# Attention and mixture-of-experts block on one core: head-by-head first loads, paired row maxima in the lead, and odd gaps for the jobs that ScalarE reads first

## The chip, the cores and the metric

The kernel runs on one core of a Trainium2 chip. The metric is device time in microseconds (us) of one execution. A core has TensorE (PE in the profile, its weight loads PEld), VectorE (DVE), ScalarE (ACT), GpSimd (POOL) and SyncE (SP, which here only starts transfers). Each takes its own instructions in order; between engines there are only semaphores. The TensorE clock is granted at one of two levels, 1.2 or 2.4 GHz; the profile shows it as a share of the higher.

## The reference, cut to what matters

```python
x = layernorm(x)                                    # 4 x 1024 tokens of 128
q, k, v = low-rank projections of x, 8 heads of 16, with biases
out = softmax(q k^T / 4) v                          # per head, 1024 x 1024
z = layernorm(x) * ln_w + ln_b
top = argmax(z @ router_w);  score = sigmoid(max(z @ router_w))   # 8 experts
routed = for the one expert of a token: (silu(z*score @ gate) * (z*score @ up)) @ down
shared = (silu(z @ sh_gate) * (z @ sh_up)) @ sh_down
result = x_in + attention + x + routed + shared     # residuals as in the two blocks
```

## The kernel before, in words

The 4096 tokens are 8 chunks of 512 (two for each of 4 batch items). Queries and keys are split into three bf16 parts (high, middle, low) and stored in DRAM (split_scr, line 106); a group is one batch item and four heads, and its parts are loaded into QS and KS by twelve transfers of 128 KB (load_piece, line 257). Eight groups are worked through.

**Three stages.** The prologue (lines 703 to 727 on DVE, 568 to 590 on ACT, 911 to 932 on PE) normalises chunks 0 and 1, projects them, splits them, stores the parts and loads group 0. Then one loop over gaps n runs on every engine: n = -48 to -1 is the lead, n = 0 to 511 the main stage. In each gap PE writes one block of scores (128 queries by 512 keys, block_of_scores, line 934) of which DVE only takes the row maximum (row_max, line 729). 32 blocks are a half of a group; the 48 blocks of the lead are ahead because the maxima of a half are needed before its exponentials. In the lead each block is also written a second time into another bank (line 948), which nobody reads.

**A cycle of the main stage** is four gaps, v = n // 4: PE writes transposed scores of one key tile for two heads in gap 0 and for two in gap 1 (scores, line 1015), ACT takes the exponentials in gaps 0 and 2 (exp, line 598), and PE multiplies by the values in gaps 2 and 3 (values, line 1028). The negated maxima ride along as extra rows of QS.

**Jobs.** Everything else is a list of 184 jobs, each in one gap, all through PSUM bank 7: PE writes the job at the end of the gap (write_job, line 958) once the job before has been read (misc_read), and ACT (read_job, line 607) and DVE (line 834) read it. Kinds: z (transposed normalised rows), nm (maxima, line 1003), out (transposed attention output), x, q, k, v (later chunks), gate, up, down (shared expert), tile and gu (39 tiles of routed rows: down projection and transpose; gate and up), rank (routing). NEED (line 46) says how many gaps a job keeps for itself, place (line 53) puts it in the first free gap from n on.

Orders that matter below: in an even gap ACT issues the exponential before the job's read; DVE handles the job of gap n after the maximum of gap n + 1; a block may be written once the block two before it has had its maximum taken (line 941). POOL takes its steps in the order of its own loop (line 479): finalize of the maxima, scale_rows for the tiles (line 435), normalisation, splits and residuals of later chunks, and the scatter and gather of rows. SP (lines 317 to 355) starts nm copies, group pieces, weights and rows.

Of the kernel before, what the change touches and what calls it, by code (L numbers as in the profile page):

```python
# [5 lines left out]
def build_kernel(nc, x, UqT, Vq, bq, UkT, Vk, bk, UvT, Vv, bv, ln_w, ln_b, router_w,  # L6
# [7 lines left out]
    P = 128  # L14
    B, S, D = x.shape
# [25 lines left out]
    LEAD = 48  # L41
    ZROWS = 7
# [3 lines left out]
    NEED = {"tile": 2, "gu": 3, "gate": 3, "up": 2, "down": 2, "out": 2, "rank": 2, "q": 2, "k": 2, "x": 1, "v": 1, "z": 2, "nm": 1}  # L46
# [44 lines left out]
    XN_AT = {AT["x", c] - 8: c for c in range(2, NCH)}  # L91
    PIECE_AT = {}
# [20 lines left out]
    with ctx:  # L113
# [3 lines left out]
        def sem(name):  # L117
# [12 lines left out]
        ZSRC = U1[:, 3072:3072 + ZROWS * ROW]  # L130
# [43 lines left out]
        ST = sb("ST", [P, 2, TC, 6])  # L174
        MV = sb("MV", [P, NCH, TC, 2])
        RSTD = sb("RSTD", [P, NCH, 2, TC])
        NEG = sb("NEG", [P, NCH, TC])
        NHALF = sb("NHALF", [P, 2 * TC])
# [27 lines left out]
        f_in, w_in, w2_in, consts, route_consts = sem("f_in"), sem("w_in"), sem("w2_in"), sem("consts"), sem("route_consts")  # L206
        fac_bd, wqkv_ps, wqkv_ready, vst_zero = sem("fac_bd"), sem("wqkv_ps"), sem("wqkv_ready"), sem("vst_zero")
        var_done, rstd_done, z_ready = sem("var_done"), sem("rstd_done"), sem("z_ready")
        pool_steps, dve_steps, route_steps = sem("pool_steps"), sem("dve_steps"), sem("route_steps")
        xn_done, z_done, res_done = sem("xn_done"), sem("z_done"), sem("res_done")  # L210
# [4 lines left out]
            "crest_done", "cmid_done", "parts_done", "parts_out"))  # L215
        group_in = [sem(f"group_in{s}") for s in range(NBUF)]
# [16 lines left out]
        N_F, N_W, N_W2 = 6, 8, 3  # L233
        N_GROUP = 2 * NSLOT

# [20 lines left out]

        def load_piece(queue, g, piece):
# [9 lines left out]
        def _(sp):  # L267
            for c in range(NCH):
                t = slice(c * TC, (c + 1) * TC)
                if c == 2:  # L270
                    sp.wait_ge(f_in, 16 * N_F)
                sp.dma_start(RES[:, t, :], x_t[:, t, :]).then_inc(x_in[c], 16)
            sp.wait_ge(consts, 1)
# [3 lines left out]
            def store_parts(c, k, done):  # L277
                sp.dma_start(split_scr[k, :, :, c * CH:(c + 1) * CH].rearrange("a p n -> p a n"),
                             PARTS[c if c < 2 else 0][:, k]).then_inc(done, 16)

            for c in range(2):
                for k in range(2):
                    sp.wait_ge(low_done, 2 * c + k + 1)
                    store_parts(c, k, pre_out)
            sp.wait_ge(pre_out, 16 * 4)
            for piece in range(0, N_GROUP, 2):
                load_piece(sp, 0, piece)
            sp.wait_ge(group_in[0], 16 * N_GROUP)
            sp.wait_ge(consts, 2)
            rows = slot_x.rearrange("(p a) d -> p a d", p=P)  # L290
            whole = NS // ZROWS * ZROWS
            sp.dma_start(rows[:, 0:whole, :].rearrange("p (n a) d -> p n (a d)", a=ZROWS),
                         ZSRC.unsqueeze(1).to_broadcast([P, NS // ZROWS, ZROWS * ROW])).then_inc(zero_out, 16)
            sp.dma_start(rows[:, whole:NS, :].rearrange("p a d -> p (a d)"),
                         ZSRC[:, 0:(NS - whole) * ROW]).then_inc(zero_out, 16)
            for piece in range(N_GROUP):
                load_piece(sp, 1, piece)
            sp.dma_start(SHGU[:, 0:I], sh_gate).then_inc(w2_in, 16)
            sp.dma_start(SHGU[:, I:2 * I], sh_up).then_inc(w2_in, 16)
            sp.dma_start(SHD[:, :, :], sh_down.rearrange("(c p) d -> p c d", p=P)).then_inc(w2_in, 16)  # L300

# [15 lines left out]
            for n in range(-LEAD, NGAP + 1):  # L317
# [7 lines left out]
                if kind == "gu" and k + 2 < NS:  # L325
                    sp.wait_ge(xe_done, k + 1)
                    load_rows(k + 2)
                    sp.wait_ge(misc_ps, IX["gu", k] + 1)
                    load_gate_up(k + 2)
# [10 lines left out]
                if n == AT["tile", 0] - 8:  # L340
                    sp.wait_ge(scat_out, 16 * NT)
                    load_rows(0)
                    load_rows(1)
                if n in PARTS_AT:
# [22 lines left out]
        def _(pool):  # L367
# [3 lines left out]
            nc.gpsimd.memset(IDF[:, :], 0.0)  # L371
            nc.gpsimd.memset(NHALF[:, :], -0.5)
            nc.gpsimd.memset(IDB[:, :], 0.0)
            o.done(nc.gpsimd.memset(ONE[:, :], 1.0))
            for m in (IDF, IDB):
                nc.gpsimd.affine_select(out=m[:, :], in_=m[:, :], compare_op=ALU.not_equal, fill=1.0,
                                        base=0, pattern=[[-1, P]], channel_multiplier=1)
            nc.gpsimd.affine_select(out=TRI[:, :], in_=ONE[:, :], compare_op=ALU.is_gt, fill=0.0,
                                    base=0, pattern=[[1, P]], channel_multiplier=-1)
            nc.gpsimd.memset(ZER[:, :], 0.0)  # L380
            nc.gpsimd.memset(ZSRC, 0.0).then_inc(consts, 1)

            for m, heads, rows in ((BLK, HG, R), (HEAD, H, DH)):
# [3 lines left out]
                                        pattern=[[rows, heads]], channel_multiplier=-1).then_inc(consts, 1)  # L387

# [15 lines left out]
            def residual(c):  # L404
                t = slice(c * TC, (c + 1) * TC)
                pool.wait_ge(xn_done, c + 1)
                pool.wait_ge(z_done, c + 1)
# [55 lines left out]
            second_root(0)  # L463
            second_root(1)
            for c in range(2, NCH):
                if c == 4:
                    o.done(nc.gpsimd.memset(VST[:, :, :, :, :, :], 0.0))
                    nc.gpsimd.memset(VST[:, :, :, :, :, DH:DH + 1], 1.0).then_inc(vst_zero, 1)
                pool.wait_ge(var_done, c + 1)
                second_root(c)  # L470
# [8 lines left out]
            for n in range(-LEAD, NGAP + 3):  # L479
# [6 lines left out]
                if n == AT["tile", 0] - 3:  # L486
                    pool.wait_ge(w_in, 16 * N_W)
                    scale_rows(0)
                if kind == "gu" and k + 1 < NS:
                    scale_rows(k + 1)  # L490
                if n in (-12, -8):
                    residual((n + 12) // 4)
                if n in XN_AT:
# [6 lines left out]
                    residual(c)  # L500
# [29 lines left out]
        def _(act):  # L530
# [3 lines left out]
            for k, t in enumerate((bq, bk)):  # L534
                act.dma_start(BQK[:, k:k + 1], t.rearrange("h (d o) -> (h d) o", o=1)).then_inc(w_in, 16)
            for k, t in enumerate((ln_w, ln_b)):
                act.dma_start(LNC[:, k:k + 1], t.rearrange("(d o) -> d o", o=1)).then_inc(w_in, 16)
            act.dma_start(RW[:, :], router_w).then_inc(w_in, 16)
            act.dma_start(BVR[:, :], bv.rearrange("h d -> (h d)").partition_broadcast(P)).then_inc(w_in, 16)
            for k, t in enumerate((ln_w, ln_b)):  # L540
                act.dma_start(LNR[:, k, :], t.partition_broadcast(P)).then_inc(w_in, 16)
            act.wait_ge(consts, 2)
            nc.scalar.activation(REC[:, 0, 0:1], ZER[:, 0:1], ACT.Exp)
# [37 lines left out]
            normalize_twice(0)  # L581
            act.wait_ge(pre_out, 16 * 4)
            for piece in range(1, N_GROUP, 2):
                load_piece(act, 0, piece)
            for c in range(1, NCH):
                normalize_twice(c)
            act.wait_ge(vst_zero, 1)
            for c in range(2):
                act.wait_ge(v_ps, c + 1)
                place_values(c, c).then_inc(v_ev, 1)  # L590

# [15 lines left out]
            def read_job(kind, k):  # L607
# [5 lines left out]
                if kind in ("q", "k"):  # L613
                    i = 0 if kind == "q" else 1
                    if i == 0:
                        if k == 2:
                            act.wait_ge(pre_out, 16 * 4)
# [8 lines left out]
                if kind == "z":  # L626
                    nc.scalar.activation(XFT[:, k * CH:(k + 1) * CH], bank, ACT.Identity, bias=LNC[:, 1:2],
# [22 lines left out]
            for n in range(-LEAD, NGAP + 1):  # L650
                v, gap = divmod(n, 4)
                if n == 0:
                    act.wait_ge(pre_out, 16 * 4)
                    act.wait_ge(zero_out, 32)
# [7 lines left out]
                read_job(*job(n))  # L662
                if n == ROUTE + 2:
# [6 lines left out]
        def _(dve):  # L670
            o = Steps(dve, dve_steps)

            def moments(c):
                dve.wait_ge(x_in[c], 16)
                for j in range(TC):
                    last = nc.vector.bn_stats(ST[:, c % 2, j, :], RES[:, c * TC + j, :])
                o.done(last)
                for j in range(TC):
                    last = nc.vector.bn_aggr(MV[:, c, j, :], ST[:, c % 2, j, :])
                o.done(last)  # L680
                nc.vector.tensor_scalar(RSTD[:, c, 0, :], MV[:, c, :, 1], EPS, None, ALU.add)
                nc.vector.tensor_scalar(NEG[:, c, :], MV[:, c, :, 0], -1.0, None, ALU.mult)
                nc.vector.tensor_scalar(RSTD[:, c, 1, :], MV[:, c, :, 1], 1.0 + EPS, EPS * EPS, ALU.mult,
# [20 lines left out]
            dve.wait_ge(consts, 4)  # L704
# [387 lines left out]
```

## Time and profile before

| | before |
|---|---|
| median of 3 runs (lowest, highest) | 602.87 us (601.43, 603.61) |
| the profiled execution, whole | 603.23 us |
| its span, first to last instruction | 601.5 us |
| PE busy, DVE busy, ACT busy, POOL busy | 90%, 71%, 60%, 41% |
| mean granted TensorE clock | 0.974 |

A busy PE is not PE at its peak: matmuls overlap, and their ends are modelled. The stages differ, so the shares of the span are read stage by stage: the prologue lasts to 38.58 us, the lead to 80.95, and the main stage follows.

### The profile page before, as it was taken

To read this page: it belongs to the slowest core of one execution; us is meant where nothing else is said; L and a number is where in the kernel's file an instruction comes from. 1 tells how busy PE (TensorE), PEld (TensorE's weight loads), DVE (VectorE), ACT (ScalarE), POOL (GpSimd) and SP (SyncE) were. 2 spreads that over 40 slices of the span, in tenths; PEclk is the share of its full clock that TensorE was granted. 3 is DMA by queue.
4 is the path that set the end of the run, shared out by engine and by line. 5 is a ranking of instruction groups with operands and counts; after the bars stand their busy time and mean duration, and the time that the engine had idled before them with its cause. 6 is when DMAs were issued, how large, how long until landed. Compare 5 with 4: busy or idle time off the path is not lost.

```text
span 601.5 us, 23281 instructions
## 1 busy us (share of the span) xinstructions
PE 542.4 (90%) x10092; PEld 296.5 (49%) x10092; DVE 426.9 (71%) x812; ACT 361.7 (60%) x526; POOL 248.2 (41%) x381
## 2 busy tenths in 40 slices
PE   7749999899989979999999999999999999999994
PEld 2315534445455545555555555655655555555341
DVE  4856688877788656687788776787788787777600
ACT  1482146745466755775667667756565666555683
POOL 5380283376574442422262462331212212154862
PEclk8859899999999989999999999999999999999998
DMA  6476000261432132233542241443432221011151
GB/s 149 137 243 153 2 3 2 72 187 55 130 87 65 49 107 71 59 116 117 144 128 70 59 124 52 135 127 106 121 99 78 58 58 46 16 35 28 33 147 45
DMA packets 62522, 52.80 MB, mean 88 GB/s; under 512 B 9107, under 2 KB 54483, under 8 KB 62419
## 3 DMA queue, kind: packets, MB, share of 16 engines
q1 hardware_dynamic: 57107, 46.01, 26.8%
q0 software_dynamic: 2048, 4.21, 2.3%
q10 hardware_dynamic: 3264, 1.09, 1.1%
q8 instruction: 79, 1.29, 0.9%
q14 instruction: 24, 0.20, 0.1%
HBM read 35.38 MB, written 15.63 MB: 85 GB/s over the span
## 4 chain that ended last, share of the span: by engine, by line
PE 65%; DVE 13%; issue 8%; ACT 5%; DMA 4%; POOL 3%; ACTq 2%; POOLq 0%
PE PS L888 50%; PE PS L1040 11%; DVE MXP L732 6%; ACT U L604 2%; PE PS L1012 1%; DVE HID L847 1%; DMA KS<-split_scr 1%; DMA LNR<-in_ln_b_dram 1%; PE PS L955 1%; DVE U L863 1%; DVE U L838 1%; ACT NMT L642 1%; PE PS L973 1%; DVE U L837 1%; DMA split_scr<-U 1%
## 5 line engine op out<-in xcount | busy, mean ns | idle before, releaser
L732 DVE TENSOR_REDUCE MXP<-PS 128x1 f32<-128x512 f32 x512 | 338.4, 688 | 127.7 <-PE PS L888 126.2
L604 ACT ACTIVATE U<-PS 128x1024 f32<-128x1024 f32 x256 | 257.9, 1024 | 111.8 <-PE PS L888 111.3
L888 PE MATMUL PS<-KS,QS 96*32 96x512 bf16 x2240 | 218.3, 391 | 21.0 <-DMA KS<-split_scr 11.4
L888 PE MATMUL PS<-QS,KS 99*32 99x512 bf16 x2048 | 158.0, 380 | 1.4 <-ACT U L604 1.3
L1040 PE MATMUL PS<-U,VST 128*32 128x256 f32 x2048 | 156.2, 381 | 0.6 <-ACT U L604 0.6
L888 PEld LDWEIGHTS PS<-KS,QS 96*32 96x32 bf16 x2240 | 60.1, 96 | 106.3 <-DVE MXP L732 69.4
L1040 PEld LDWEIGHTS PS<-U,VST 128*32 128x32 f32 x2048 | 66.5, 111 | 43.3 <-issue 6.5
L888 PEld LDWEIGHTS PS<-QS,KS 99*32 99x32 bf16 x2048 | 59.0, 97 | 43.8 <-ACT U L604 6.5
L420 POOL CAST NMP<-NMF 128x16 bf16<-128x16 f32 x48 | 9.8, 204 | 120.3 <-DVE NMF L739 118.1
L457 POOL TENSOR_TENSOR RES<-RES,U 128x256 f32<-128x256 f32 x16 | 11.7, 731 | 114.3 <-DVE U L863 114.3
L888 PE MATMUL PS<-U,WGU 128*32 128x128 f32 x1248 | 41.5, 273 | 4.8 <-ACT NMT L642 3.2
L888 PEld LDWEIGHTS PS<-U,WGU 128*32 128x32 f32 x1248 | 34.5, 110 | 15.7 <-ACT NMT L642 5.6
L888 PE MATMUL PS<-XFT,SHGU 128*32 128x512 f32 x256 | 33.9, 599 | 2.6 <-DVE HID L847 1.2
L519 POOL DMA_INDIRECT ZALL<-slot_y,DSTI x32 | 30.7, 959 | 10.9 <-issue 10.1
L511 POOL DMA_INDIRECT slot_x<-ZALL,DSTI x32 | 31.1, 971 | 9.0 <-issue 9.0
L638 ACT ACTIVATE U<-PS 128x256 f32<-128x256 f32 x39 | 14.9, 382 | 25.4 <-PE PS L888 25.4
L441 POOL TENSOR_TENSOR U<-U,LNR 128x128 f32<-128x128 f32 x39 | 17.7, 454 | 29.6 <-DMA U<-slot_x 29.6
L888 PE MATMUL PS<-WD,U 128*32 128x128 f32 x624 | 24.6, 276 | 4.3 <-DVE U L863 2.0
L443 POOL TENSOR_SCALAR U<-U 128x128 f32<-128x128 f32 x39 | 23.5, 602 | 3.9
L888 PEld LDWEIGHTS PS<-WD,U 128*32 128x32 f32 x624 | 16.0, 109 | 17.2 <-DVE U L863 4.9
L631 ACT ACTIVATE U<-PS 128x128 f32<-128x128 f32 x39 | 10.8, 278 | 20.8 <-PE PS L888 20.6
L428 POOL TENSOR_TENSOR QF<-QF,PARTS 128x1024 f32<-128x1024 f32 x6 | 12.8, 2135 | 25.3 <-ACT PARTS L621 25.3
(132 smaller groups left out, 511.3 us busy)
## 6 DMA issues: line engine op xcount, KB each, us to landing
QS<-split_scr SPq DMA_DIRECT2D x48, 128.0 KB, 3.6
split_scr<-PARTS SPq DMA_DIRECT2D x14, 384.0 KB, 3.1
KS<-split_scr SPq DMA_DIRECT2D x42, 128.0 KB, 3.1
WGU<-in_gate_w_dram SPq DMA_DIRECT2D x39, 128.0 KB, 2.1
WGU<-in_up_w_dram SPq DMA_DIRECT2D x39, 128.0 KB, 2.1
WD<-in_down_w_dram SPq DMA_DIRECT2D x39, 128.0 KB, 2.3
U<-slot_x SPq DMA_DIRECT2D x39, 64.5 KB, 2.4
slot_y<-U SPq DMA_DIRECT2D x39, 64.0 KB, 1.5
```

What stands on the lines that cost most here:

```text
L428: nc.gpsimd.tensor_tensor(QF0[:, :, :], QF0[:, :, :], PARTS0[:, :, 0, :], ALU.subtract).then_inc(crest_done, 1)
L441: o.done(nc.gpsimd.tensor_tensor(XE[:, k % 2, :], rows, LNR[:, 0, :], ALU.mult))
L443: nc.gpsimd.tensor_scalar(XE[:, k % 2, :], XE[:, k % 2, :], score, None, ALU.mult).then_inc(xe_done, 1)
L457: nc.gpsimd.tensor_tensor(dst, dst, OTM[:, :, :, :].rearrange("p t h d -> p t (h d)"), ALU.add).then_inc(o_done, 1)
L511: pool.indirect_dma_start(out=slot_x[:, :], out_offset=bass.IndirectOffsetOnAxis(ap=DSTI[:, t:t + 1], axis=0), in_=ZALL[:, t, :], in_offse ...
L519: pool.indirect_dma_start(out=ZALL[:, t, 0:D], out_offset=None, in_=slot_y[:, :], in_offset=bass.IndirectOffsetOnAxis(ap=DSTI[:, t:t + 1], ...
L604: nc.scalar.activation(PR[:, (v % 2) * 2 + hp], PS[:, 2 * hp:2 * hp + 2, :], ACT.Exp, scale=SCALE).then_inc(p_done, 1)
L631: last = nc.scalar.activation(XET[:, :], PS[:, 7, D:D + P], ACT.Copy)
L638: nc.scalar.activation(THR[:, :], PS[:, 7, 0:I], ACT.Tanh, scale=0.5).then_inc(tile_th, 1)
L732: nc.vector.tensor_reduce(MXP[:, i % 2, j // 2, j % 2:j % 2 + 1], PS[:, 4 + j % 2, :], AX.X, ALU.max).then_inc(a_max, 1)
L888: last = mm(dst[cols], lhsT[:, cols], rhs, **flags)
L1040: last = mm(PS[j * VM:(j + 1) * VM, 6, q], VST[:, b % 2, g, kt, j, :], PR[:, (v % 2) * 2 + j // 2, j % 2, q], start=(kt == 0 and part == 0 ...
```

## The change

The diff, cut. Four things are in it.

Planner: more jobs need two gaps, and those that ACT reads first go into odd gaps from n = 0 on; gu follows tile after two gaps; chunks start at other gaps.

```diff
+    Z_LATE = 5
-    NEED = {"tile": 2, "gu": 3, "gate": 3, "up": 2, "down": 2, "out": 2, "rank": 2, "q": 2, "k": 2, "x": 1, "v": 1, "z": 2, "nm": 1}
+    NEED = {"tile": 2, "gu": 3, "gate": 3, "up": 2, "down": 2, "out": 2, "rank": 2, "q": 2, "k": 2, "x": 2, "v": 2, "z": 2, "nm": 2}
+
+    ODD = ("tile", "gu", "q", "k", "x", "v", "nm")
-        while not fits(n, kind):
+        while not fits(n, kind) or n % 2 == 0 and n >= 0 and kind in ODD:
-            place(n + 3, "gu", k)
-    for b, n in zip(range(1, B), (4, 100, 220)):
+            place(n + 2, "gu", k)
+    for b, n in zip(range(1, B), (4, 66, 190)):
+    RES_AT = {AT["k", c] + 9: c for c in range(2, NCH)}
```

Lead: blocks go to banks 2, 3 and 4, 5 in turn, and one reduction takes two blocks; a gap with a job has no second write.

```diff
+        def block_bank(m):
+            return 2 + m % 2 if m < LEAD and m // 2 % 2 else 4 + m % 2
             def row_max(m):
                 i, j = divmod(m, BPH)
+                if m < LEAD:
+                    if m % 2:
+                        dve.wait_ge(a_ps, m + 1)
+                        bank = block_bank(m - 1)
+                        nc.vector.tensor_reduce(MXP[:, i % 2, j // 2, :], PS[:, bank:bank + 2, :], AX.X, ALU.max).then_inc(a_max, 2)
+                    return
+                if g == 0:
+                    if qh == 0 and j % (2 * TC) == 0:
+                        pe.wait_ge(head_in[head], 16 * 2 * len(RUNS))
+                elif qh == 0 and j == 0:
-                if m >= 2:
-                    pe.wait_ge(a_max, m - 1)
+                if m < 4:
+                    pe.wait_ge(rest_done, 4 if m < 2 else 2)
+                elif m < LEAD:
+                    pe.wait_ge(a_max, m // 2 * 2 - 2)
                 else:
-                    pe.wait_ge(rest_done, 2 + m + 1)
+                    pe.wait_ge(a_max, max(m - 1, LEAD))
-                if m < LEAD:
-                    mm4(PS[:, 2 + kh, :], queries, keys, start=True, stop=True)
+                if m < LEAD and m - LEAD not in taken:
+                    mm4(PS[:, kh, :], queries, keys, start=True, stop=True)
```

Prologue: group 0 comes head by head, three transfers for a head's queries and three for its keys; the last parts are stored in smaller pieces; ACT waits for the two biases alone; other constants, the row of ones, group 1 and the zeroed slots move behind.

```diff
+        RUNS = ((0, 3), (3, 2), (5, 1))
+        N_PRE = 6
+        def load_head(queue, h, k):
+            T, which = ((QS, Q_PART), (KS, K_PART))[k]
+            for first, n in RUNS:
+                src = split_scr[k, which[first]:which[first] + 1 if k == 0 else which[first] + n, h * DH:(h + 1) * DH, 0:S]
+                if k == 0:
+                    src = src.to_broadcast([n, DH, S])
+                queue.dma_start(T[first * DH:(first + n) * DH, 0, h, :], src).then_inc(head_in[h], 16)
+            for k in range(2):
+                sp.wait_ge(mid_done, 2 + k + 1)
+                store_parts(1, k, pre_out, slice(0, 2))
+            for k in range(2):
+                sp.wait_ge(low_done, 2 + k + 1)
+                store_parts(1, k, pre_out, slice(2, 3))
+            sp.wait_ge(pre_out, 16 * N_PRE)
+            load_head(sp, 0, 1)
+            load_head(sp, 1, 1)
+            for h in range(2, HG):
+                load_head(sp, h, 1)
+                load_head(sp, h, 0)
...
-                    act.wait_ge(w_in, 16 * N_W)
+                    act.wait_ge(b_in, 32)
...
+            for h in range(2):
+                load_head(act, h, 0)
+            normalize_twice(1)
+            normalize_twice(2)
```

Around it: DVE takes the moments of chunks 2 to 4 before the lead and of 5 to 7 in it; POOL normalises chunks 5 to 7 for z itself; residuals of later chunks move; tile rows are scaled two tiles ahead and loaded three ahead.

```diff
-            for c in range(2, NCH):
-                moments(c)
+            moments(2, 3, 4)
+                if n == 5 - LEAD:
+                    moments(5, 6, 7)
+                else:
+                    o.done(root(c, 1))
+                    for j in range(TC):
+                        last = nc.gpsimd.tensor_scalar(ZALL[:, c * TC + j, 0:D], RES[:, c * TC + j, :], MV[:, c, j, 0:1],
+                                                       RSTD[:, c, 1, j:j + 1], ALU.subtract, ALU.mult)
+                    last.then_inc(z_late, 1)
-                if n == AT["tile", 0] - 3:
-                    pool.wait_ge(w_in, 16 * N_W)
+                if n == AT["tile", 0] - 5:
+                    pool.wait_ge(r_in, 16 * N_R)
                     scale_rows(0)
-                if kind == "gu" and k + 1 < NS:
-                    scale_rows(k + 1)
+                    scale_rows(1)
+                if kind == "tile" and k + 2 < NS:
+                    scale_rows(k + 2)
-                    residual(c)
+                if n in RES_AT:
+                    residual(RES_AT[n])
+                    if k == 0:
+                        for piece in range(N_GROUP):
+                            load_piece(sp, 1, piece)
+                        zero_slots()
+                if kind == "gu":
+                    if k + 3 < NS:
+                        sp.wait_ge(xe_done, k + 2)
+                        load_rows(k + 3)
```

## Rows read from the trace of the kernel before

**Rows 1.** The page: engines over the span, and the granted clock in 40 slices.
```profile
PE 542.4 (90%) x10092; PEld 296.5 (49%) x10092; DVE 426.9 (71%) x812; ACT 361.7 (60%) x526; POOL 248.2 (41%) x381
...
PEclk8859899999999989999999999999999999999998
```

**Rows 2.** Busy time by stage (PE, PEld, DVE, ACT, POOL, clock, DMA share, GB/s).
```profile
38.58:70.04 31.46, 30.40 (x352) 15.62 (x352) 20.42 (x33) 11.23 (x23) 5.17 (x7) 0.91 0.50 146
...
81.90:564.80 482.90, 452.56 (x8888) 255.03 (x8884) 369.32 (x648) 311.36 (x443) 190.93 (x297) 1.00 0.28 82
```

**Rows 3.** Chain of waits in order of time, prologue (start, us, what).
```profile
7.60 7.22 DMA LNR<-in_ln_b_dram
...
16.64 3.46 PE PS L888 x16
...
23.02 4.54 DMA split_scr<-U
...
31.10 7.44 DMA KS<-split_scr
```

**Rows 4.** Timeline, prologue (start, us, engine, line; idle before and its releaser).
```profile
10.28 3.50 PE L888 MATMUL PS<-XNT,WQKV 128*32 128x512 f32 x16 [1.52 <-ACT XNT L570]
...
27.58 3.83 SPq L264 DMA_DIRECT2D QS<-split_scr  x6
```

**Rows 5.** DMA queues from 28 to 38.6 us: packets, MB, share of 16 engines.
```profile
q1 hardware_dynamic: 480, 0.79, 34.9%
q10 hardware_dynamic: 480, 0.79, 29.2%
```

**Rows 6.** Chain of waits, one round of four gaps of the lead.
```profile
50.68 0.70 DVE MXP L732
...
51.43 1.21 PE PS L888 x16
52.64 0.59 PE PS L973 x4
53.23 0.79 PE PS L955 x8
54.02 0.36 PE PS L888 x4
```

**Rows 7.** Timeline: DVE and POOL work that the lead will hold.
```profile
22.91 0.86 DVE L676 BATCH_NORM_STATS2 ST<-RES 128x6 f32<-128x128 f32 x4
...
24.61 1.01 POOL L391 TENSOR_TENSOR RSTD<-RSTD,NHALF 128x4 f32<-128x4 f32 x1 [10.98 <-DVE RSTD L683]
...
75.18 6.68 DVE L732 TENSOR_REDUCE MXP<-PS 128x1 f32<-128x512 f32 x11 [0.54 <-PE PS L888]
...
77.25 3.14 POOL L400 TENSOR_SCALAR XN<-RES,MV,RSTD 128x128 f32<-128x128 f32 x4
```

**Rows 8.** Timeline of ACT, first exponential of four cycles of the main stage.
```profile
489.67 1.02 ACT L604 ACTIVATE U<-PS 128x1024 f32<-128x1024 f32 x1 [0.83 <-PE PS L888]
...
493.15 1.02 ACT L604 ACTIVATE U<-PS 128x1024 f32<-128x1024 f32 x1 [0.63 <-PE PS L888]
...
505.34 1.02 ACT L604 ACTIVATE U<-PS 128x1024 f32<-128x1024 f32 x1 [0.57 <-PE PS L888]
...
509.45 1.02 ACT L604 ACTIVATE U<-PS 128x1024 f32<-128x1024 f32 x1 [1.56 <-PE PS L888]
```

**Rows 9.** Waits of PE and PEld, 82 to 580 us (total, times, longest).
```profile
PE PS L888 <- ACT NMT L642: 5.6, 10, 0.7
PE PS L888 <- POOL U L443: 5.4, 2, 3.9
PE PS L888 <- DVE U L863: 3.7, 11, 0.3
...
PEld PS L888 <- ACT NMT L642: 11.1, 11, 1.2
PEld PS L888 <- DVE U L863: 9.0, 11, 0.8
```

More of the change, by code:

```diff
@@ L215, in build_kernel @@
             "crest_done", "cmid_done", "parts_done", "parts_out"))
+        head_in = [sem(f"head_in{h}") for h in range(HG)]
         group_in = [sem(f"group_in{s}") for s in range(NBUF)]
@@ L231, in build_kernel @@
         block = ctx.enter_context(nc.Block())
-        N_F, N_W, N_W2 = 6, 8, 3
+        N_F, N_W, N_W2, N_R = 6, 3, 3, 3
         N_GROUP = 2 * NSLOT
+        Z_JOB = {AT["z", c]: c for c in range(NCH)}
+        def block_bank(m):
+            return 2 + m % 2 if m < LEAD and m // 2 % 2 else 4 + m % 2
         def job(n):
@@ L272, in _, with store_parts @@
                 sp.dma_start(RES[:, t, :], x_t[:, t, :]).then_inc(x_in[c], 16)
+            for k, t in enumerate((ln_w, ln_b)):
+                sp.dma_start(LNC[:, k:k + 1], t.rearrange("(d o) -> d o", o=1)).then_inc(w_in, 16)
+            sp.dma_start(RW[:, :], router_w).then_inc(w_in, 16)
+            def store_parts(c, k, done, parts=slice(0, NPART)):
+                sp.dma_start(split_scr[k, parts, :, c * CH:(c + 1) * CH].rearrange("a p n -> p a n"),
+                             PARTS[c if c < 2 else 0][:, k, parts]).then_inc(done, 16)
+            for k in range(2):
+                sp.wait_ge(low_done, k + 1)
+                store_parts(0, k, pre_out)
+            for k in range(2):
+                sp.wait_ge(mid_done, 2 + k + 1)
+                store_parts(1, k, pre_out, slice(0, 2))
+            for k in range(2):
+                sp.wait_ge(low_done, 2 + k + 1)
[6 more added lines that the diff above has]
+                load_head(sp, h, 0)
             sp.wait_ge(consts, 1)
@@ L275, in _ @@
                          ONEB[:, :].unsqueeze(1).to_broadcast([NPART, NBUF * HG * S // P, P])).then_inc(ones_in, 16)
[L277 to L297, printed above, removed]
+            sp.dma_start(BVR[:, :], bv.rearrange("h d -> (h d)").partition_broadcast(P)).then_inc(r_in, 16)
+            for k, t in enumerate((ln_w, ln_b)):
+                sp.dma_start(LNR[:, k, :], t.partition_broadcast(P)).then_inc(r_in, 16)
             sp.dma_start(SHGU[:, 0:I], sh_gate).then_inc(w2_in, 16)
@@ L324, in _ @@
                                      NMT[a * HG:(a + 1) * HG, :]).then_inc(nm_in, 16)
[L325 to L329, printed above, removed]
+                    if k == 0:
[6 more added lines that the diff above has]
+                        load_rows(k + 3)
+                    if k + 2 < NS:
+                        sp.wait_ge(misc_ps, IX["gu", k] + 1)
+                        load_gate_up(k + 2)
                 if kind == "tile" and k >= 1:
@@ L370, in _ @@
             nc.gpsimd.memset(ONEB[:, :], 1.0).then_inc(consts, 1)
-            nc.gpsimd.memset(IDF[:, :], 0.0)
-            nc.gpsimd.memset(NHALF[:, :], -0.5)
-            nc.gpsimd.memset(IDB[:, :], 0.0)
             o.done(nc.gpsimd.memset(ONE[:, :], 1.0))
[L375 to L381, printed above, removed]
+            o.done(nc.gpsimd.memset(VST[:, 1], 0.0))
             for m, heads, rows in ((BLK, HG, R), (HEAD, H, DH)):
@@ L534, in _ @@
             for k, t in enumerate((bq, bk)):
[L535 to L543, printed above, removed]
+                act.dma_start(BQK[:, k:k + 1], t.rearrange("h (d o) -> (h d) o", o=1)).then_inc(b_in, 16)
+            act.wait_ge(consts, 1)
+            nc.scalar.activation(REC[0:NPART, 0, 0:1], ONEB[:, 0:1], ACT.Exp)
             def high(c, k):
@@ L580, in _ @@
             middle(1, 1)
[L581 to L586, printed above, removed]
             act.wait_ge(vst_zero, 1)
@@ L662, in _ @@
                 read_job(*job(n))
+                if n + 8 in Z_JOB and 3 <= Z_JOB[n + 8] < Z_LATE:
+                    normalize_twice(Z_JOB[n + 8])
                 if n == ROUTE + 2:
@@ L671, in _, with moments @@
             o = Steps(dve, dve_steps)
[L673 to L676, printed above, removed]
+            nc.vector.memset(VST[:, 0], 0.0).then_inc(vst_half, 1)
+            def moments(*chunks):
+                for c in chunks:
+                    dve.wait_ge(x_in[c], 16)
+                    for j in range(TC):
+                        last = nc.vector.bn_stats(ST[:, c % 3, j, :], RES[:, c * TC + j, :])
                 o.done(last)
-                for j in range(TC):
-                    last = nc.vector.bn_aggr(MV[:, c, j, :], ST[:, c % 2, j, :])
+                for c in chunks:
+                    for j in range(TC):
+                        last = nc.vector.bn_aggr(MV[:, c, j, :], ST[:, c % 3, j, :])
                 o.done(last)
-                nc.vector.tensor_scalar(RSTD[:, c, 0, :], MV[:, c, :, 1], EPS, None, ALU.add)
-                nc.vector.tensor_scalar(NEG[:, c, :], MV[:, c, :, 0], -1.0, None, ALU.mult)
-                nc.vector.tensor_scalar(RSTD[:, c, 1, :], MV[:, c, :, 1], 1.0 + EPS, EPS * EPS, ALU.mult,
+                t = slice(chunks[0], chunks[-1] + 1)
+                nc.vector.tensor_scalar(RSTD[:, t, 0, :], MV[:, t, :, 1], EPS, None, ALU.add)
+                nc.vector.tensor_scalar(NEG[:, t, :], MV[:, t, :, 0], -1.0, None, ALU.mult)
+                nc.vector.tensor_scalar(RSTD[:, t, 1, :], MV[:, t, :, 1], 1.0 + EPS, EPS * EPS, ALU.mult,
                                         ALU.add).then_inc(var_done, 1)
```

77 lines of the change are left out of this document (54 added, 23 removed).

## Prediction, made before the changed kernel was run

> **What bounds the kernel now.** I read the shares and the granted clock first, then the busy time by stage, then the chain and timeline of each stage, at last PE's waits.
>
> PE is busy for 90% of the span and mostly at the full clock [rows 1]. By stage it is less even. The prologue, to 38.58 us, has two slow-clock spells and is a chain [rows 3]: ACT waits for the last constant (LNR, landed at 14.82), the second chunk's projection starts at 16.64, the last store of the parts ends at 23.02 + 4.54 = 27.56, and group 0 has landed at 31.10 + 7.44 = 38.54. In the lead's first part no engine is full: PE 30.4 and DVE 20.4 of 31.46 us [rows 2]. A round of four gaps there is a circle [rows 6]: maximum .70, second write 1.21, transposes .59, logits .79, blocks .36, a job of .1 between: 3.72 us. The last 16 gaps have no z job and go at the pace of the maxima, 6.68 / 11 = .607 each [rows 7].
>
> In the main stage PE is busy 452.6 of 482.9 us and DVE 369 [rows 2], yet PE waits in known places: NMT 11.1 us, the out jobs' read 9.0, POOL 5.4 (PEld and PE rows overlap, so I take the larger of each) [rows 9]. Exponentials of cycles without a job are 2.61 us apart; all excess over that from n = 0 to 467 adds up to about 52 us (my count over the exponentials' rows, too many to print). In two cycles with one gu each they are 3.48 and 4.11 us apart [rows 8]. In the first, the next job comes three gaps later, in the second four. Of the 39 gu, 11 have the next job four or more gaps away, and all 11 lose .62 to .66 us; the others lose .09 at most, in even and odd gaps alike. The loss is DVE's: without a job close by it takes the gu's two reads ahead of a maximum for which PE waits.
>
> **The change, part by part.** The profiled execution took 603.23 us, .4 above the median of 602.87; the sum starts from 603.2.
>
> *Prologue.* ACT no longer waits for LNR, so the first projection, 10.28 + 3.50 = 13.78 [rows 4], sets its pace. The second starts about 1.7 (a full clock for the first) to 3.4 us earlier, say 3 with what follows it. The last store holds a third of the parts: between 2.5, a guess of a third plus latency, and the 4.54 of [rows 3]; I take 3.3. So the parts are in DRAM at about 27.56 − 3 − 1.2 = 23.3. The first block then needs a quarter of the rows: three issues per queue instead of six, 3.83 / 2 = 1.9 [rows 4], and 2 to 7.44 us of flight [rows 3]. That is 27.2 to 32.6; I take **30**, nearer the middle since a quarter of the bytes doesn't bring a quarter of the latency. Gain 8.6. Stores, loads of constants and the zeroed slots moved behind on SP cost nothing while nobody waits for them before the first nm copy.
>
> *Lead.* 24 pairs replace 48 maxima. A pair costs 2 × .607 = 1.21 without any saving per instruction [rows 7], and 1.14 with a .07 saving that I guess; 24 take 27.4 to 29.1. The gain is the lookahead: two pairs may be in flight, the second write goes where a job is, so a round falls from 3.72 to PE's own 3.0 to 3.2 (3.72 less the .70 that stands ahead of PE [rows 6]). Over 8 rounds, 31.46 / 3.72, that is −4 to −6. Against it: moments of three chunks now lie in the lead, 3 × 4 × .86 / 4 plus their aggregation, about 4.3 on DVE [rows 7]; POOL behind them has three roots and normalisations (1.01 + 3.14 + .1, together 12.8), six more roots (6.1) and memsets and iotas (2.7) = 21.6 us before finalize, which makes the first nm 2 to 3 late. I take −2 (bounds −6 and +3). The first main exponential then comes at 80.95 − 10.6 = **70.4**.
>
> *Main, gu.* The new plan, worked from the planner's lines, has 28 gu with the next job at least four gaps away, and 11 at three: 17 more × .63 = **+10.7** [rows 8]. Bounds: 0 if the odd gap hides it, +18 if the pair of gaps also delays others.
>
> *Main, nm and out.* The 10 nm that had a job one gap behind lose that neighbour: −7.5 (5.6 to 11.1 [rows 9]). Out now has three gaps behind it in 12 cases: −6.4 (3.7 to 9.0 [rows 9]).
>
> *Main, POOL.* The stall of 3.9, of 5.4 in two waits [rows 9], and the half clock after it go as rows are scaled two tiles ahead: −5.5. In exchange, residuals, finalize and two scale_rows come close together at n = 80 to 93, some 12 us on POOL; what is late next there is job x of chunk 5, +.5 to +2; I take 1. The x and v jobs with two gaps: −1.5. Four gates with the next job four gaps away: +1.2, priced from gu. Sum of these: −5.8.
>
> Main altogether +10.7 − 7.5 − 6.4 − 5.8 = −9.0 (bounds −20 and +4). The tail is ACT's and keeps its length; the last out jobs give −.5.
>
> Sum: 603.2 − 10.6 − 9.0 − .5 = 583.1.
>
> **The rivals.** *A*, the forecast, 576 to 590.
>
> *B: odd gaps work.* If a job read by ACT in a gap without an exponential hides DVE's extra work too, the +10.7 is gone, and some of the gate and up stalls (about 7 of the 52) with it: 583 − 18 = 565. For it: the stalls at nm come from a read behind an exponential [rows 9]. Against it: gu lost the same in odd and even gaps before.
>
> *C: the head loads crawl.* A head's runs are 3, 2 and 1 blocks of partitions. If a transfer is spread only as far as its first dimension divides, its rows queue on two or three of the 16 engines. Price: 64.1% of 16 engines over 10.6 us for 768 rows of 2 KB is .141 us per row [rows 5]; 66 rows of a head on the busiest engine take 9.3 us. From 24.4 heads land at 33.7, 43, 52.3 and 61.6; after head 3, 12 pairs remain: n = 0 at 78 to 79, total 592. For it: a piece of before had a first dimension of 16, and its 64.1% of all engines' time [rows 5] cannot come from a few of them; these have 3, 2 and 1. Against it: no row shows a transfer with so few. The Trainium skill ("DMA: Bandwidth & Descriptors", "Why a DMA increments its semaphore by 16 and not by 1") says that the number of engines is the largest up to 16 that divides both sides' slowest dimension, which gives this rival's 592 in place of A's 583; no row here shows it.
>
> *D, slower: DVE's catch-up after every job.* If the .62 is lost after any job that DVE reads (gu 39, gate 16, up 16, down 8, out 15: 94) even at a distance of three, because odd gaps put its reads ahead of the maximum for which PE waits, the main stage's stalls rise from 52 to 71 and more with nm: 583 + 9.0 + 18.7 = 610. It beats the prologue's gain from about 60 of the 94 on. Against it: at three gaps gu lost .09 at most [rows 8].
>
> *E: the lead keeps its pace and the main stage comes out even,* because the new waits on POOL eat what nm and out give: 603.2 − 8.6 + 2 to 8 = 596 to 603.
>
> **How the numbers follow.** A .53, C .17, B .12, E .11, D .07. Predicted is A's 583. The range goes from 569 to 600: it takes in A with its bounds, C and half of E, and leaves out B and D, .19. A measurement of this kernel can tell about .5%, 3 us, from no change. Faster by more than that, under 599.9: A + B + C and .04 of E = .86; within it .07; slower .07.
>
> **What would show it.** Prologue: PE's first block near 30 us and the last store shorter than 4.54. Were the first block at 30 and the wait for heads 1 to 3 long, with few DMA engines busy, C is right. Lead: pair maxima of 1.14 to 1.21, rounds near 3.1, first exponential at 70 to 72, with a wait for POOL's finalize ahead of nm 0. Main: cycles with a gu whose next job is four gaps away 4.1 us long, those at three 3.5; the waits on NMT and on the out read nearly gone, and no POOL wait of 3.9. B is right if gu cycles at four gaps are 3.5; D if those at three are 4.1. The forecast is wrong at its largest term if a gu's loss has another cause than DVE's order, and by up to 9 us if the first heads fly as long as the group did.

## The result, and the profile after

The changed kernel is a little faster, by less than half of what was forecast: the ratio to the kernel before is 0.9875 (0.9854 to 0.9897), 7.5 us of 602.5; forecast were 583 us, 20 less. Its 20 executions lie between 590.3 and 607.8 us (median 598.5) and follow their mean granted clock, .978 in the shortest and .943 in the longest; the 20 of before lie between 600.4 and 603.6 (median 602.5). The ratio, as every ratio below, is taken over the executions near the shortest, here the ten under 599 us; over all 20 the medians are only 4.0 us apart. The profiled execution took 591.72 us (span 590.0) and stands for the faster end.

The page after, the shares and the clock [rows 1]:

```profile
PE 533.5 (90%) x10056; PEld 301.1 (51%) x10056; DVE 422.4 (72%) x777; ACT 357.9 (61%) x514; POOL 256.3 (43%) x390
...
PEclk9866999999999999999999999999999999999998
```

Busy time by stage, first before, then after (PE, PEld, DVE, ACT, POOL, clock, DMA share, GB/s). The lead goes from the first block to the first main exponential, the main stage from there to the exponential of v = 116:

```profile
38.58:81.91 43.33, 42.11 (x500) 20.10 (x504) 30.66 (x50) 11.82 (x25) 15.71 (x22) 0.90 0.37 107
81.91:560.73 478.82, 448.48 (x8828) 253.30 (x8824) 366.11 (x642) 308.82 (x440) 187.34 (x294) 1.00 0.29 82
```
```profile
25.00:32.80 7.80, 0.00 (x0) 0.03 (x1) 0.00 (x0) 3.18 (x8) 0.84 (x2) 0.52 0.25 81
32.80:78.36 45.56, 41.29 (x456) 22.31 (x456) 31.63 (x53) 9.87 (x17) 29.14 (x38) 0.82 0.17 47
78.36:550.05 471.69, 444.77 (x8828) 256.32 (x8832) 366.79 (x643) 308.87 (x440) 190.47 (x297) 1.00 0.31 91
```

The difference of the spans, 11.5 us, comes from three places: the first block starts 5.8 us earlier (38.58 to 32.80), the lead is **2.2 us longer**, the main stage 7.1 shorter; .8 is the tail. In the lead the clock is .82 after and .90 before. In both kernels it is at the lower of its two levels, .50 (half clock below), for about the first 6 us of the lead (after from 25.3 to 39.0 us, before from 30.6 to 44.2); after has 10.2 us more of it later, before 3.4.

The chain of waits after, prologue and lead (start, us, what):

```profile
13.61 8.85 PE PS L960 x176
22.46 10.35 issue
32.80 2.32 PE PS L960 x20
...
38.55 1.22 DVE MXP L799
39.77 2.34 DVE ST L739 x12
...
42.13 0.92 DVE MV L743 x12
...
44.57 0.40 PE PS L960 x4
...
46.71 3.11 PE PS L960 x28
...
52.37 3.11 PE PS L960 x28
...
62.40 0.40 PE PS L960 x4
62.80 0.59 PE PS L1051 x4
63.38 0.79 PE PS L1033 x8
64.18 0.36 PE PS L960 x4
...
64.63 1.24 DVE MXP L799
```

Three things stand there. For 10.35 us PE has nothing ("issue" is the wait for the first heads). At 39.77 the chain goes through the moments of chunks 5 to 7 on DVE. At full clock a round of four gaps is 3.51 us (62.40 to 65.91): both blocks of a pair, transposes, logits and a pair's maximum are one circle; before it was 3.72 [rows 6]. Where the chain is at 46.71 and 52.37, the same round takes 5.66. The windows say why (columns as above):

```profile
39.00:42.00 3.00, 2.99 (x40) 1.91 (x36) 3.00 (x13) 2.17 (x5) 0.00 (x0) 1.00 0.26 83
42.00:45.00 3.00, 0.43 (x5) 0.20 (x6) 2.93 (x18) 0.14 (x1) 1.42 (x2) 1.00 0.13 51
45.00:48.00 3.00, 3.00 (x28) 2.17 (x32) 1.26 (x2) 2.31 (x5) 3.00 (x5) 0.64 0.26 73
48.00:51.00 3.00, 3.00 (x27) 1.62 (x19) 1.83 (x2) 0.09 (x1) 2.90 (x4) 0.50 0.58 107
```

PE stands still for 2.6 us (42 to 44.57) while DVE is full with the moments; from 45.8 the granted clock is .50, until 56.1.

In the main stage, 82 to 545 us, the waits (total, times, longest) that answer to [rows 9]:

```profile
PEld PS L960 <- DVE MXP L802: 64.7, 170, 1.6
PE PS L960 <- DVE MXP L802: 16.7, 36, 1.5
...
PEld PS L960 <- DVE U L933: 2.6, 12, 0.8
PE PS L960 <- DMA QS<-NMT: 2.6, 1, 2.6
```

The waits for the read of NMT and for POOL's rows are gone, that for the out read (now L933) fell from 9.0 to 2.6. A wait for the single maxima has come up, in PE's rows 16.7 us against 8.3 before (in PEld's 64.7 against 55.8):

```profile
PE PS L888 <- DVE MXP L732: 8.3, 19, 1.2
```

And one wait is new, 2.6 us for the copies of nm 3 (the maxima of half 3). The chain of waits around it:

```profile
176.73 2.12 POOL PARTS L483
...
178.87 0.38 SPq L309
...
180.33 0.67 SPq L367
...
181.71 1.69 DMA QS<-NMT
...
183.45 1.27 PE PS L960 x20
```

POOL ends the split of chunk 4 late, SP's store of it (L309) waits for that, and the nm copies (L367) stand behind the store. The cycle of n = 88 takes 6.29 us; 3.49 was its length before.

### The profile page after: what moved, and what is told of

It is laid out like the page before. It is cut to its first block, busy times and chain, and to the rows that moved or that the text cites. A ratio compares the mean times of both kernels' runs of the same rounds, so it can differ in the third digit from the quotient of the medians.

```text
span 590.0 us, 23219 instructions
## 1 busy us (share of the span) xinstructions
PE 533.5 (90%) x10056; PEld 301.1 (51%) x10056; DVE 422.4 (72%) x777; ACT 357.9 (61%) x514; POOL 256.3 (43%) x390
## 4 chain that ended last, share of the span: by engine, by line
PE 67%; DVE 20%; issue 7%; ACT 2%; POOL 1%; DMA 1%; SPq 0%; POOLq 0%; DVEq 0%; ACTq 0%
PE PS L960 51%; PE PS L1118 12%; DVE MXP L802 8%; DVE MXP L799 3%; DVE U L908 2%; PE PS L1090 2%; DVE U L907 2%; DVE HID L917 1%; PE PS L1033 1%; ACT PARTS L679 1%; PE PS L1051 1%; ACT U L662 1%; DVE RES L925 1%; DVE ST L739 1%; PE PS L966 1%
## 5 line engine op out<-in xcount | busy, mean ns | idle before, releaser
L802 DVE TENSOR_REDUCE MXP<-PS 128x1 f32<-128x512 f32 x464 | 306.9, 687 | 103.6 <-PE PS L960 101.3
L960 PEld LDWEIGHTS PS<-KS,QS 96*32 96x32 bf16 x2204 | 62.3, 96 | 117.0 <-DVE MXP L802 66.7
L1118 PEld LDWEIGHTS PS<-U,VST 128*32 128x32 f32 x2048 | 67.8, 110 | 41.3 <-issue 5.3
L799 DVE TENSOR_REDUCE MXP<-PS 128x2 f32<-128x1024 f32 x24 | 28.4, 1218 | 24.5 <-PE PS L960 24.5
L960 PEld LDWEIGHTS PS<-U,WGU 128*32 128x32 f32 x1248 | 36.1, 109 | 6.9 <-DVE U L933 0.3
L583 POOL DMA_INDIRECT ZALL<-slot_y,DSTI x32 | 30.7, 959 | 11.0 <-issue 10.4
L441 POOL TENSOR_TENSOR RSTD<-RSTD,NHALF 128x4 f32<-128x4 f32 x16 | 16.2, 1013 | 29.6 <-DVE RSTD L748 29.2
## 6 DMA issues: line engine op xcount, KB each, us to landing
U<-slot_x SPq DMA_DIRECT2D x39, 64.5 KB, 2.3
```

The lines of the kernel that those rows point to most:

```text
L441: return nc.gpsimd.tensor_tensor(v, v, NHALF[:, 0:TC], ALU.pow)
L583: pool.indirect_dma_start(out=ZALL[:, t, 0:D], out_offset=None, in_=slot_y[:, :], in_offset=bass.IndirectOffsetOnAxis(ap=DSTI[:, t:t + 1], ...
L799: nc.vector.tensor_reduce(MXP[:, i % 2, j // 2, :], PS[:, bank:bank + 2, :], AX.X, ALU.max).then_inc(a_max, 2)
L802: nc.vector.tensor_reduce(MXP[:, i % 2, j // 2, j % 2:j % 2 + 1], PS[:, block_bank(m), :], AX.X, ALU.max).then_inc(a_max, 1)
L960: last = mm(dst[cols], lhsT[:, cols], rhs, **flags)
L1118: last = mm(PS[j * VM:(j + 1) * VM, 6, q], VST[:, b % 2, g, kt, j, :], PR[:, (v % 2) * 2 + j // 2, j % 2, q], start=(kt == 0 and part == 0 ...
```

## The experiments

All are edits of the changed kernel, compared with the kernel before; main stage means first exponential to that of v = 116 in the profile.

**1. Moments out of the lead.** Chunks 5 to 7 in the prologue, when DVE is idle.

```diff
+            moments(5, 6, 7)
...
-                if n == 5 - LEAD:
-                    moments(5, 6, 7)
```


> The changed kernel with the moments of chunks 5 to 7 taken in the prologue, right behind those of 2 to 4, when DVE is idle. Theory (the moments in the lead stop PE for 2.6 us, the clock falls on that and stays at half for about 9 us): DVE's 3.6 us at 39.7 to 43.3 are gone, no half clock after 39 us, rounds of the lead all 3.5 us instead of two of 5.6; first exponential at about 71 instead of 78.4, a profiled run about 7 us under the changed kernel's 591.7, and the runs lie closer together than its 590 to 608. Rival (PE has become too thin in the lead, since gaps with a job have no second write, and the clock falls anyway): a half clock of some 10 us stays in the lead, first exponential at 75 to 76, gain 2.6 at most, and the spread stays.

Measured: 0.9744 (0.9702 to 0.9786), profiled 585.65, 6.1 under the changed kernel. The first exponential is at 71.24, and no half clock is left between 36.3 and 97.7 us:

```profile
36.00:71.24 35.24, 32.31 (x432) 18.20 (x424) 26.67 (x25) 9.69 (x17) 19.29 (x27) 1.00 0.21 54
```

That is the theory's 71. The lead, 32.40 to 71.24, is now 4.5 us shorter than before. But the runs did not come closer together: three at 585.7 to 586.3, three at 604.5 to 604.9 with a mean clock of .943. The moments explain the profile's loss, not the spread.

**2. A second write in every gap.**

```diff
-                if m < LEAD and m - LEAD not in taken:
+                if m < LEAD:
```


> The changed kernel with the second write of a block in every gap of the lead again, gaps with a job included (9 more writes of four matmuls). Theory (moments stop PE): the half clock at 47 to 57 us stays, first exponential at 78 to 81. Rival (thin PE): the clock stays full from 39 us on, first exponential at 72 to 75, and the runs lie within some 4 us of each other.

Measured: 0.9884 (0.9851 to 0.9917), 593.2 to 607.8 us. In its profile (604.62) the half clock comes at 45.4, after the same stop at the moments, and stays to 76.1, longer than either expectation had it; the first exponential is at 89.43. So in this profile more writes for PE neither prevented the fall nor hastened the return.

**3. DVE reads a gu one maximum later** where the next job is four or more gaps away.

```diff
+    LATE = {n for n in taken if taken[n][0] == "gu" and not any(n + d in taken for d in (1, 2, 3))}
...
-                read_job(*job(n - 1))
+                if n - 1 not in LATE:
+                    read_job(*job(n - 1))
+                if n - 2 in LATE:
+                    read_job(*job(n - 2))
```


> The changed kernel; DVE reads a gu whose next job is four or more gaps away (28 of 39) one maximum later. Theory (the loss of .62 to .66 us per such gu is the maximum after next being late behind the two reads, and the next job gives DVE time to catch up): these cycles go from 4.1 to about 3.5 us, main stage 14 to 17 us shorter, a profiled run at about 575 to 577. Rival (DVE has too much to do in four gaps, whatever the order): the wait only moves to the next block, 0 to 3 us.

Measured: 0.9727 (0.9683 to 0.977), 581.5 to 591.7 us; main stage 460.15 us against 471.69, 11.5 shorter where 14 to 17 were expected. The cycles behind gu gain 14.2; those of n = 20, 24 and 92, at the two places where this profile has half clock in the stage (6.8 us in all), lose 2.8. The timeline of ACT for the cycle behind gu 22 (its next job four gaps on), changed kernel and then this one:

```profile
369.00 1.94 ACT L662 ACTIVATE U<-PS 128x1024 f32<-128x1024 f32 x2 [0.24 <-PE PS L960]
372.89 1.02 ACT L662 ACTIVATE U<-PS 128x1024 f32<-128x1024 f32 x1 [0.18 <-PE PS L960]
```
```profile
375.13 1.94 ACT L663 ACTIVATE U<-PS 128x1024 f32<-128x1024 f32 x2 [0.24 <-PE PS L964]
378.43 1.03 ACT L663 ACTIVATE U<-PS 128x1024 f32<-128x1024 f32 x1 [0.18 <-PE PS L964]
```

3.89 and 3.30: the cycle lost .59 and has it back. It is the same behind 23 of the 28 such gu (.57 to .64 each); behind three more it is .21 to .23. In the changed kernel PE waits .43 to .54 us for a maximum in the next cycle behind 27 of the 28, and behind none of the 11 with the next job three gaps on; in this run behind four. The wait did not move to the next block, so DVE's order is the cause, and not its load.

**4. Group 0 by two heads, in pieces of 16 partitions.**

```diff
-            for first, n in RUNS:
-                src = split_scr[k, which[first]:which[first] + 1 if k == 0 else which[first] + n, h * DH:(h + 1) * DH, 0:S]
...
+            for slot in range(NSLOT):
+                src = split_scr[k, which[slot], h * DH:(h + 2) * DH, 0:S].rearrange("(h d) t -> d h t", h=2)
+                queue.dma_start(T[slot:KR:NSLOT, 0, h:h + 2, :], src).then_inc(head_in[h], 16)
```


> The changed kernel with group 0 loaded by two heads at a time in pieces of 16 partitions as before (24 transfers of 64 KB, as many as the changed kernel's 24). Theory (the runs of 3, 2 and 1 blocks of the changed kernel go through at most three DMA engines, its DMA share is .19 to .20 = 3 of 16 while they fly): DMA share of .4 or more from 25 us, first block at 28 to 30 instead of 32.8, all heads in by 37. Rival (number of transfers and flight time set it): first block at 32 to 34.

While the first heads fly, changed kernel and then this one:

```profile
24.00:32.50 8.50, 0.00 (x0) 0.00 (x0) 0.00 (x0) 3.18 (x8) 1.77 (x4) 0.58 0.24 78
```
```profile
24.00:28.50 4.50, 0.00 (x0) 0.00 (x0) 0.00 (x0) 2.40 (x7) 1.70 (x4) 0.58 0.69 175
```

The first block starts at 28.54 instead of 32.80 with as many transfers (.5 of that is the loads' own start, 22.17 instead of 22.65). Its time is not clear (586.5 to 601.0 us), as in this profile the half clock lasts from 24.8 to 58.9 us.

**5. PE kept busy until the heads arrive,** on top of experiment 1.

```diff
-            keep_busy(24)
+            keep_busy(66)
```


> The changed kernel with two edits: the moments of chunks 5 to 7 in the prologue, and PE's idle time ahead of the first block (22.4 to 32.4 us) filled with repeated products that nobody reads (66 of them instead of 24). Theory (the lead runs at half clock in the runs of 604 us because it starts at half clock, after PE's idle time, and its rounds with z jobs don't bring the clock back): clock full from 22 to 97 us, first exponential at 67 to 69 instead of 71.2, a profiled run at about 582.5, and all runs within 5 us. Rival (the rounds of the lead are too thin for the full clock): half clock in the lead again, runs spread from 583 to 605.

Measured: 0.9719 (0.9701 to 0.9738), five executions between 584.7 and 585.9. The clock is full from the start of the lead, first exponential at 70.36 where 67 to 69 were expected. A short half clock at 61.1 to 64.5 costs some of that; experiment 7, with none in its lead, has it at 69.43. The spread is gone with PE's idle time ahead of the lead.

**6. The same without the moments' edit:** only the 66 products.

> The changed kernel with one edit: PE's idle time ahead of the first block is filled with repeated products (66 instead of 24), the moments of chunks 5 to 7 stay in the lead. Theory (two idle times of PE each cost the clock, that ahead of the lead and that of 2.6 us at the moments): the lead starts at the full clock, but the half clock comes back some 3 us after the moments' stop, for 10 to 40 us; runs spread over 12 us or more, 588 to 605. Rival (the start alone decides): full clock through the lead, runs within 5 us, at about 588 (e5_busy's 584.8 and the 2.6 to 3.6 of the moments).

Measured: 0.9845 (0.9781 to 0.9909), 589.3 to 604.1 us. The clock is full to 42.2, PE stops at the moments, and it falls again:

```profile
39.00:42.00 3.00, 0.32 (x8) 0.10 (x4) 2.93 (x20) 0.35 (x1) 1.12 (x2) 1.00 0.21 71
42.00:45.00 3.00, 3.00 (x20) 2.67 (x20) 0.95 (x1) 1.64 (x4) 3.00 (x5) 0.53 0.13 51
```

So with either idle time left the executions spread (experiments 1 and 6), and with both gone they lie within 1.2 to 3.5 us (experiments 5 and 7 to 9, 17 executions). Experiment 11 shows that this is not the whole cause.

**7. The old rules of the planner,** on top of experiment 5 (x, v and nm keep one gap, no odd gaps, gu after three gaps).

```diff
-        while not fits(n, kind) or n % 2 == 0 and n >= 0 and kind in ODD:
+        while not fits(n, kind):
...
-            place(n + 2, "gu", k)
+            place(n + 3, "gu", k)
```


> The kernel with the two edits of e5_busy, and in the planner the old rules: x, v and nm keep one gap, no kind is bound to odd gaps, gu follows tile after three gaps. By hand that leaves 14 gu with the next job four or more gaps away instead of 28, 11 nm with a job one gap behind, 12 out with one two gaps behind. Theory of the prediction (gu at four gaps .62, nm .75, out .55): main stage from first exponential to that of v = 116 grows by 8.3 + 6.5 + 1 - 8.7 = 7 us, from 472 to 479; no wait for POOL of 3.9 us. Rival (the odd gaps themselves cost or give nothing): 470 to 474.

Measured: 592.4 us, 0.9843 (0.9821 to 0.9866); main stage 481.64 against 473.87 in experiment 5, 7.8 longer where 7 were expected; both profiles have 6.8 us of half clock in this stage. Its waits (total, times, longest):

```profile
PEld PS L959 <- ACT NMT L701: 11.1, 11, 1.4
PEld PS L959 <- DVE U L934: 10.0, 13, 0.8
PE PS L959 <- DVE MXP L803: 9.3, 22, 1.2
```

NMT's 11.1 and the out read's 10.0 are back, the wait for maxima is down again.

**8. Single maxima in the lead,** on top of experiment 5.

```diff
-                if m < LEAD:
-                    if m % 2:
-                        dve.wait_ge(a_ps, m + 1)
-                        bank = block_bank(m - 1)
-                        nc.vector.tensor_reduce(MXP[:, i % 2, j // 2, :], PS[:, bank:bank + 2, :], AX.X, ALU.max).then_inc(a_max, 2)
-                    return
```


> The kernel with the two edits of e5_busy, and the 48 maxima of the lead taken one by one again, in the same four banks and with the same waits of PE. Theory (a pair costs DVE as much as two singles, and the four banks alone give the lookahead): singles of .61 to .69 us, first exponential within 1 us of e5_busy's. Rival (pairing is what shortens the lead): rounds of four gaps 3.7 to 4.0 instead of 3.5 us, the last 16 gaps .7 per block instead of .56, first exponential 4 to 6 us later.

Measured: 581.8 us, 0.9664 (0.964 to 0.9688), **3 us faster** than with pairs; neither expectation had it so. The chain, first of experiment 5 (pairs), then of this one:

```profile
35.69 0.40 PE PS L959 x4
36.09 0.58 PE PS L1050 x4
36.68 0.79 PE PS L1032 x8
37.47 0.36 PE PS L959 x4
...
37.92 1.24 DVE MXP L800
```
```profile
40.27 1.62 PE PS L953 x28
41.90 0.58 PE PS L1044 x4
42.48 0.79 PE PS L1026 x8
```

With pairs DVE is in the round (3.51 us). With singles the first block of the pair is reduced while PE does the z job, and the round is PE's own: 3.01 us (40.27 to 43.28). At the end of the lead, without z jobs, pairs are a little quicker: 7.03 us for 6 pairs, pauses between them included (.59 a block), against 7.86 for 13 singles (.60).

**9. The z jobs in odd gaps,** behind both blocks of a pair, on top of experiment 5.

```diff
-        place(4 * c - LEAD + 2, "z", c)
+        place(4 * c - LEAD + 3, "z", c)
```


> The kernel with the two edits of e5_busy, and the z jobs of the lead in odd gaps, behind both blocks of a pair instead of between them. Theory (a round of 3.5 us is the circle of first block .40, transposes .59, logits .79, second block .36 and maximum 1.24, since the pair around a z job is reduced only when the job is written): rounds of 3.0 to 3.3 us, first exponential 1.5 to 4 us earlier. Rival (PE's own work sets the round): 3.4 to 3.5, no change.

Measured: 582.2 us, 0.9685 (0.9653 to 0.9716); rounds of 3.00 us, first exponential 4.1 earlier (66.26; some of that is the half clock of experiment 5's profile). What made the round was the pair that is split by a job, not the pairing as such.

**10. Five edits together:** experiments 1, 3, 4, 8 and 48 products.

> The changed kernel with five edits together: moments of chunks 5 to 7 in the prologue; 48 products in PE's idle time; group 0 by two heads in pieces of 16 partitions; single maxima in the lead; gu with the next job four or more gaps away read one maximum later. If the gains add: e7_singles' 581.8, less 11.5 to 15 for the gu, less 3.5 to 4 for the loads: 563 to 567. If the earlier heads only wait elsewhere (z jobs, POOL's roots) or the gu's gain is lost to the next limit: 568 to 572.

Measured: 565.2 us, 0.9382 (0.9353 to 0.9411), as the sum of the gains said. One of its six executions was at 589.8; it is the profiled one, with half clock from 31.4 to 79.2, after an idle time of PE of 1.95 us ahead of the first block. That the idle time is the cause is not shown, as no shorter execution was profiled.

**11. The same with 58 products and the stores of parts three gaps later.**

```diff
-    PARTS_AT = {AT["k", c] + 11: c for c in range(2, NCH)}
+    PARTS_AT = {AT["k", c] + 14: c for c in range(2, NCH)}
```


> The kernel of e9_all with two edits: 58 products instead of 48 in PE's idle time, so that it ends close to the arrival of the first heads, and the parts of a chunk stored three gaps later (14 instead of 11 gaps behind job k), behind the copies of nm 3 on SP instead of ahead of them. Theory (the 2.6 to 2.8 us lost in the cycle of n = 88 are nm 3's copies queued on SP behind a store that waits for POOL's split): no wait of PE for the copies of NMT, 561 to 563 in all runs, none near 590. Rival (nm 3 is late on POOL itself): the wait stays, 564 to 565.

Measured: 565.8 us, 0.9386 (0.9361 to 0.9411), no gain over experiment 10, and again one execution in six was long (580.5). Its cause isn't shown: the profile, of a shorter one, has .25 us of idle time ahead of the first block and no half clock in the lead. The wait for the nm copies is gone, the cycle of n = 88 takes 3.48 us; the next one takes 8.50, and PE waits for POOL's normalisation of chunk 5. The wait, and the chain ahead of it, with the residual of 2.5 us between its two lines:

```profile
PE PS L957 <- POOL XN L446: 2.8, 1, 2.8
```
```profile
164.01 2.11 POOL PARTS L479
...
168.72 3.14 POOL XN L446 x4
```

So POOL itself is late there, as the rival of the expectation had it, though not with the wait that it named; the order on SP only decided who waits for it.

## Why the prediction was right or wrong

**Parts in DRAM: right.** The second projection starts at 13.61 (3.0 earlier), the heads are issued at 22.65; forecast was 23.3.

**First block at 30: wrong, 32.80.** The step that failed took the first heads' flight for 2 to 7.4 us and expected little from its shape. Three of the six issues on ACT's queue take 2.3 of its 4.64 us, so head 0 has been issued by about 25.0, an estimate, and its flight took 7.8. Rival C's mechanism happened: while they fly the DMA share settles at three of 16 engines (.20 x 16 = 3.2), and in experiment 4 another shape brought the first block 4.3 us earlier:

```profile
30.50:32.50 2.00, 0.00 (x0) 0.00 (x0) 0.00 (x0) 0.03 (x1) 0.00 (x0) 0.50 0.20 76
```

By the rule of the Trainium skill ("DMA: Bandwidth & Descriptors", "Why a DMA increments its semaphore by 16 and not by 1") runs of three and two blocks use three and two engines; the trace agrees with its .20. Only C's price was too high: at 76 GB/s on three engines a row of 2 KB takes .081 us, not the .141 worked out of a time when all 16 were loaded [rows 5], and PE did not wait for the later heads.

**Lead 2 us shorter: wrong, 2.2 longer; the largest miss.** Two steps failed. First, the moments were put on DVE at 4.3 us (3.6 measured) and counted as beside other work; they stood in PE's way for 2.6, and that stop brought the half clock, in which two rounds took 5.66 instead of 3.51. Experiment 1 gave back 7.1 us (first exponential from 78.36 to 71.24; forecast was 70.4 for the start of gap 0, 1 us ahead of it). Second, the lookahead of two pairs was to bring rounds of 3.0 to 3.2, PE's own time. PE's time was right (3.01, 3.00 in experiments 8 and 9), but the prediction did not see that a pair is reduced as a whole, and that the z job lies between its two blocks: 3.51. The feared delay of nm 0 behind POOL's chain, 2 to 3 us, did not come: POOL waited 4.5 us for DVE's NMF there. By luck that covered the second miss: without the moments (experiment 1) the lead is 4.5 shorter than before, more than the forecast's 2.

**Main stage -9.0: nearly right, -7.1.** One of its sums is wrong: -5.5 + 1 - 1.5 + 1.2 is -4.8, not -5.8, so its own terms give -8.0, and 584.1 in all. The gu: nearly all cycles behind a gu with four gaps lose about .6, as forecast, and experiment 3 gives that back. NMT and out: 11.1 and 9.0 fell to 0 and 2.6, and came back with the old rules. The net of the planner's rules, put at 7 us ahead of experiment 7, was 7.8. The POOL stall at n = 120 went (9.75 us for that cycle before, 3.90 after), but of the exchange I had put at 1 for x of chunk 5 it is 2.8, taken by nm 3's copies behind a store. What x and v gave with two gaps is not shown: the cycle of n = 20, in which PE waits for maxima behind the routing steps on DVE, takes 6.75 instead of 4.40 us, that of n = 16 3.91 instead of 5.93, and n = 0 to 31 together .7 less than before. And the count of 52 us is not what it is said to be: 117 cycles in the 482.9 us of [rows 2] are 177.5 above 117 x 2.61, and PE stands idle for only 30.3 of the 482.9. Only rivals B and D used it.

**The range and the median.** The sum was made against a profiled execution. Against the 591.7 of after its 583.1 is 8.6 off: 2.8 prologue, 4.2 lead, 1.9 main (1.0 of it the wrong sum), less .3 tail. That other executions are up to 16 us longer was not thought of: the half clock at the start of the lead stands nowhere in the sum, and that the median of 598.5 still lies in the range of 569 to 600 is luck. Experiments 1, 5 and 6 show that the spread hangs on this start and on the stop at the moments, though not on them alone (experiment 11). Where a long execution spends the time is shown only by the profiles of experiments 2, 3 and 10: in the lead. That of experiment 10 took 589.75 us, 23.2 more than experiment 11's, and its first exponential comes at 84.84 instead of 64.38, 20.5 later. Of the rivals, B fell (gu in odd gaps with four gaps behind lose as before), D fell (behind none of the 11 gu with three gaps does PE wait for a maximum), and E's 596 to 603 holds the median with the wrong half: the lead lost, the main stage gained. C's numbers fit the profiled execution by luck: its 592 and its n = 0 at 78 to 79 stand beside 591.7 and a first exponential at 78.4, but PE did not wait for the later heads; the moments, the half clock and the split pairs took that time.

## What to carry to other kernels

Before work is moved into a stretch because an engine has room there on average, ask what the bounding engine waits for while it runs: 3.6 us on an engine that is two thirds busy cost 7. A wider instruction or a deeper buffer helps only if nothing slow lies between the parts that it joins, and a read that is moved behind the instruction for which the next engine waits can be worth more than a new plan of jobs (11.5 us here). When one head's data is cut out of a large load, keep the shape that spreads it.

## What was not expected of the hardware

Three DMA engines carried 76 GB/s, about 25 each, while before the whole group of 1.57 MB on 16 [rows 5] took 11 us [rows 3, 4]. And the half clock is easily caught and slowly lost in a stage that is otherwise full: after stops of PE of 2.5 to 3 us it lasted 6.8, 10.2, 30.7 and 41 us (experiment 6, the changed kernel, experiments 2 and 3) while PE was busy all the time, and 47.8 us after one of 1.95 (experiment 10); a window of experiment 3 well inside (columns as above):

```profile
57.00:60.00 3.00, 3.00 (x26) 1.85 (x30) 1.15 (x1) 0.49 (x1) 2.77 (x4) 0.50 0.00 0
```
